# Register columns of the attention output added by two short matmuls in PSUM, in place of a GpSimd addition

## The edit

GpSimd's stage `registers` and its semaphore `of_ready` are gone. In `c2` the tails are transposed first. Behind the transpose of each half c a matmul adds into its first five columns: the weights are the tails `on[0:TT, 1, 0:P]` (105 rows, 128 columns, f32), and what is moved is five columns of the identity, those at rows 64c + 36 to 64c + 40. `project` waits for ScalarE's copy.

```diff
@@ second phase, GpSimd
-            def registers(n, k, half):
-
-                pool.wait_ge(s["of_copied"], n + 1)
-                pool.sem_inc(s["pool_turn"], 1)
-                main, tails = (of[k % 2][:, at:at + KC * w].rearrange("p (c t) -> p c t", c=KC) for at, w in ((0, P), (OFT, GAP)))
-                pool.tensor_tensor(main[:, :, 0:REG], main[:, :, 0:REG], tails[:, :, TAIL:QTAIL], ALU.add).then_inc(s["of_ready"], 1)
-
-            run_steps(pool, [(1, B, values), (3, B, biased), (3, B, registers), (0, B, negate)], 0, *LOOP, NSTEP, 4)
+            run_steps(pool, [(1, B, values), (3, B, biased), (0, B, negate)], 0, *LOOP, NSTEP, 4)
@@ second phase, TensorE
             def c2(n, k, half):
 
                 pe.wait_ge(s["on_ready"], 2 * n + 2)
+                pe.transpose(pX[:, 0, OFT:OFT + TT], on[0:TT, 1, 0:P], ident[0:TT, 0:TT])
                 for c in range(KC):
                     pe.transpose(pX[:, 0, c * P:(c + 1) * P], on[:, 0, c * P:(c + 1) * P], ident)
-                mm = pe.transpose(pX[:, 0, OFT:OFT + TT], on[0:TT, 1, 0:P], ident[0:TT, 0:TT])
+
+                    mm = pe.matmul(pX[:, 0, c * P:c * P + REG], on[0:TT, 1, 0:P], ident[0:TT, GAP * c + TAIL:GAP * c + QTAIL],
+                                   start=False, stop=True, skip_group_check=True)
                 mm.then_inc(s["c2_done"], 1)
@@
                     if part < 2:
-                        pe.wait_ge(s["of_ready"], n + 1)
+                        pe.wait_ge(s["of_copied"], n + 1)
```

More of the change, by code:

```diff
@@ L951, in second_phase @@
         names = ("set_up dve_set_up a_done a_max mh_ready mt_done mt_evac b_done b_clear e_ready pv_done os_ready c1_done rd_ready on_ready "
-                 "c2_done of_copied of_ready vm_set vm_ready pool_turn f_done hb_ready out_ready pe_turn").split()
+                 "c2_done of_copied vm_set vm_ready pool_turn f_done hb_ready out_ready pe_turn").split()
         s = {n: sem(n) for n in names}
```

## The program it belongs to

```python
def masked_attn(tok_mask):
    key_mask = jnp.concatenate([jnp.ones((Bx, REG), bool), tok_mask], axis=1)
    l = jnp.where(key_mask[:, None, None, :], logits, -jnp.inf)
    a = jax.nn.softmax(l, axis=-1)
    return jnp.einsum('bhqk,bkhd->bqhd', a, v)
x_pos = masked_attn(pos)
x_neg = masked_attn(~pos)
reg_out = (x_pos[:, :REG] + x_neg[:, :REG]) * 0.5
tok_out = jnp.where(pos[:, :, None, None], x_pos[:, REG:], x_neg[:, REG:])
out = jnp.concatenate([reg_out, tok_out], axis=1).reshape(Bx, Nx, Cx)
return out @ W_proj + b_proj
```

## Baseline

| | before |
|---|---|
| time, median of 3 (lowest, highest) | 619.62 us (618.3, 620.17) |
| the profiled execution: time, span | 620.52 us, 618.7 us |
| PE busy | 563.4 us, 91% of the span |
| DVE busy | 417.7 us, 68% |
| ACT busy | 331.9 us, 54% |
| POOL busy | 139.5 us, 23% |
| PE busy from 420 to 460 us | 37.55 of 40 us, granted clock 1.00 |
| chain that ended last, by engine | PE 75%, DVE 9%, ACT 5%, issue 5%, POOL 2% |

### Profiler output for the unedited kernel

One profiled execution on the slowest core, in us unless ns is written; L12 is line 12 of the kernel. 1 busy time (PEld: TensorE's weight loads), 2 busy tenths in 40 slices (PEclk: granted clock), 3 DMA queues, 4 the chain that ended last, 5 costly groups with the idle time before them and its releaser, 6 DMA issues.

```text
span 618.7 us, 24466 instructions
## 1 busy us (share of the span) xinstructions
PE 563.4 (91%) x8641; PEld 385.4 (62%) x8641; DVE 417.7 (68%) x1084; ACT 331.9 (54%) x859; POOL 139.5 (23%) x348
## 2 busy tenths in 40 slices
PE   4767899999999999978997999999999999999995
PEld 3655677777776777656774655555555555555552
DVE  0246778888888888873155677777777777777731
ACT  0015355656565565553325566666667666666671
POOL 4010111221121122310202133223322233322320
PEclk9978999999999999998997699999999999999997
DMA  7741155444554533469211132233322233322100
GB/s 229 210 141 48 54 94 87 96 89 105 103 98 96 117 73 72 108 143 122 42 15 27 49 89 83 81 92 91 84 68 78 80 91 87 83 84 77 57 25 23
DMA packets 67370, 53.94 MB, mean 87 GB/s; under 512 B 44568, under 2 KB 56728, under 8 KB 67320
## 3 DMA queue, kind: packets, MB, share of 16 engines
q1 hardware_dynamic: 67320, 53.27, 36.8%
HBM read 30.19 MB, written 18.19 MB: 78 GB/s over the span
## 4 chain that ended last, share of the span: by engine, by line
PE 75%; DVE 9%; ACT 5%; issue 5%; POOL 2%; DMA 2%; SPq 1%; DVEq 0%; POOLq 0%; ACTq 0%
PE pO L1227 13%; PE pP L484 11%; PE pB L1175 9%; PE pX L1280 9%; PE pX L1244 3%; PE pP L454 3%; PE pV L484 3%; PE pS L484 3%; PE pB L167 3%; PE pO L167 3%; PE pT L491 3%; ACT of L1330 2%; PE pX L1258 2%; PE pA L1175 2%; DVE x L800 2%
## 5 line engine op out<-in xcount | busy, mean ns | idle before, releaser
L1396 DVE TENSOR_REDUCE mx<-pA 128x3 f32<-128x492 f32 x256 | 159.4, 664 | 77.9 <-PE pA L1175 77.7
L1336 ACT ACTIVATE em<-pB 128x507 f32<-128x507 f32 x256 | 142.0, 592 | 34.7 <-PE pB L1175 34.4
L1175 PE MATMUL pB<-early 51*64 51x169 f16 (+1 forms) x1536 | 92.3, 243 | 5.7 <-DVE mx L1396 2.2
L1175 PE MATMUL pA<-early 50*64 50x164 f16 (+1 forms) x1536 | 90.2, 241 | 0.0
L1227 PE MATMUL pO<-em,vm 128*32 128x169 f32 (+1 forms) x2048 | 81.6, 322 | 0.0
L1175 PEld LDWEIGHTS pB<-early 51*64 51x64 f16 (+1 forms) x1536 | 55.8, 104 | 38.9 <-issue 30.2
L1280 PE MATMUL pX<-wp,of 128*128 128x256 f32 (+2 forms) x256 | 56.4, 413 | 12.7 <-POOL of L1044 12.7
L484 PE MATMUL pP<-x2t,wqk 128*128 128x328 f16 x384 | 59.9, 306 | 4.2 <-DVE x2t L848 2.7
L1227 PEld LDWEIGHTS pO<-em,vm 128*32 128x32 f32 (+1 forms) x2048 | 40.9, 109 | 31.5 <-issue 24.8
L1175 PEld LDWEIGHTS pA<-early 50*64 50x64 f16 (+1 forms) x1536 | 52.5, 105 | 1.7 <-issue 1.7
L484 PEld LDWEIGHTS pP<-x2t,wqk 128*128 128x128 f16 x384 | 35.7, 98 | 25.4 <-issue 5.5
(11 more groups left out here) (174 smaller groups left out, 1004.5 us busy)
## 6 DMA issues: line engine op xcount, KB each, us to landing
q_stack<-qhl SPq DMA_DIRECT2D x64, 84.5 KB, 3.5
k_stack<-khl SPq DMA_DIRECT2D x64, 82.0 KB, 5.1
early<-k_stack SPq DMA_DIRECT2D x64, 82.0 KB
early<-q_stack SPq DMA_DIRECT2D x56, 89.8 KB
vall<-x2t SPq DMA_DIRECT2D x15, 328.0 KB, 4.8
out<-ot SPq DMA_DIRECT2D x16, 256.0 KB
early<-xt SPq DMA_DIRECT2D x9, 384.0 KB, 3.7
h<-txt SPq DMA_DIRECT2D x16, 184.0 KB
```

What stands on the lines that cost most here:

```text
L1175: mm = pe.matmul(bank[c][GAP * m:GAP * m + w, u * rw:(u + 1) * rw], left[k][at:at + rows, slot * lw + c0:slot * lw + c0 + w], right[k][at: ...
L1336: nc.scalar.activation(em[:, i, :], pB[i % 2][:, 0:3 * TQ], ACT.Exp).then_inc(s["e_ready"], 1)
L1396: dve.tensor_reduce(mx[k % 2][:, 3 * first:3 * first + 3], pA[first % 2][:, 0:3 * T].rearrange("p (u t) -> p u t", t=T), AX_X, ALU.max).th ...
```

## Expected

The prediction took TensorE to set the second phase's pace: 13.1 us added by the matmuls less 11.2 us of removed wait made 1.9 us slower, 621.5 us, with a range from 614.5 to 630.

## On the chip

Slower: a run takes 1.9% more time than it did.

The kernel became slower: 631.08 us (630.77 to 632.06) against 619.62 us, a ratio of 1.0191 with a 95% interval of 1.0171 to 1.0211. The profiled span went from 618.7 to 629.1 us.

A forecast was written before the change was run, and what follows sets the result against it.

The forecast's parts named there:

- TensorE sets the pace, and the projection's wait behind GpSimd goes: Second phase: TensorE stands once an item, at the projection behind GpSimd's addition, 12.7 us over 31 stops, 0.41 us each.
- Of the 0.40 us a sooner projection brings, 0.35 are kept: Projection without GpSimd: it may start 0.40 us sooner, 0.35 us an item counted as kept, 11.2 us removed over 32.
- close: After the sooner projection: ScalarE's exponential for the next sets' bank comes close, so 0.35 us an item is counted as kept.
- Two short matmuls cost 0.41 us an item: Added matmuls on TensorE's chain: four new 128-column loads and short passes cost 0.41 us an item, 13.1 us in all.
- two bare loads: New matmuls' weight loads: of four, two hide behind the transposes and two stand bare, 0.22 us an item.
- four short passes: New matmuls' five-column passes: four an item, estimated at some 0.03 us each.
- The transposition that lost the cover of its load: Second transposition on TensorE: its own load is no longer covered, 0.07 us an item.
- dearest case: New matmuls: if all four loads stand at their full 193 ns, 0.77 us an item, a time near 633 us.

## Afterwards

### Why the prediction was wrong

The measured outcome, 11.5 us slower (631.08 us against 619.62), has one main cause: the two matmuls cost about 0.30 us on every item (one of 32 sequences) on the path that sets the pace, and the removal of GpSimd gives almost nothing back. With the two matmuls alone, GpSimd's addition kept, the kernel took 629.75 us (ratio 1.0175); with GpSimd's wait taken away alone, it took 616.23 us (0.9957). The forecast was 621.5 us, with 630 as its upper end: 13.1 us for the matmuls less 11.2 us for the wait.

**TensorE sets the pace, and the projection's wait behind GpSimd goes.** Right. The idle time ahead of the projection (the multiplication by the output weights) fell from 12.7 to 1.0 us, and PE's stretch from the end of `c2`, the transpositions ahead of it, to the projection went from 1.03 to 0.63 us on each item.

**Of the 0.40 us a sooner projection brings, 0.35 are kept.** This is the step that failed. Measured, 0.06 us an item were kept (8.55 us an item before, 8.49 with only the wait removed), and over the run some 2.4 us of the forecast 11.2. Whoever looks only at the stage that waits sees a saving; but another stage soon behind it waits too. An item's logits are computed in eight sets. Behind the projection come sets 0 and 1 of the next step, and set 1 needs the buffer of `pB` that the exponential of set 7 frees. ScalarE works through one queue: the copy of `pX`, set 6's exponential, two copies of `pO`, set 7's exponential. In the changed kernel that exponential ends 1.84 us behind the start of the copy (449.30 less 447.46), and PE's set 1 starts 0.30 us later still. Both the path over GpSimd and this one begin at the end of the transpositions, so the second one was there before, covered by the first: on odd items set 1 started 0.32 us behind the exponential (444.19 against 443.87) and had 0.02 us to gain, on even ones 0.38 and 0.48 us in turn, and so 0.08 and 0.18 to gain. The mean of these is 0.08 us, beside the 0.06 measured. The forecast named this exponential, but took it to be "close" without subtracting the two times; the rows for that were in the trace of the kernel before. The Trainium skill says, in TensorE: Matmul & The Clock Gate, section "Architectural detail: the array is 16× 32×32, not 1× 128×128", that ScalarE's queue is strictly first in, first out. The traces agree: with one copy of `pO` left out of that queue, set 7's exponential came 0.27 us sooner, an item took 8.52 in place of 8.78 us and the kernel 622.43 us, while a maximum on VectorE shortened by 0.38 us (0.66 to 0.28) left the item at 8.78 us.

**Two short matmuls cost 0.41 us an item.** The kind of cost was right, the size too large: 0.30 us by the chain of waits (`c2` took 0.47 us before and 0.76 after), and 0.28 us by the pace with the matmuls alone. Each matmul has two records with two loads of 128 columns, as forecast. The forecast put 0.22 us on two bare loads and 0.12 us on four short passes; the four records with all their loads take 0.24 us. The transposition that lost the cover of its load pays 0.06 us, beside 0.07 forecast. The price of a bare load was taken from how the recorded length of a load grows from 36 to 128 columns, and that length is not a price: a load of 128 columns is recorded at 143 ns ahead of a transposition and at 193 ahead of the projection, and the new ones at 200 ns, where two of them with their passes take 0.12 us. The Trainium skill, in TensorE: Matmul & The Clock Gate, section "LDWEIGHTS (loading the stationary operand)", gives a load as columns / 1.2 ns, about 107 ns for 128 columns; as an estimate by it, four bare loads would be 0.43 us. The trace does not agree, with 0.24 us for the loads and the passes together; whether a load is shorter here or partly hidden, no run separates. On the sum this error went the other way: 32 x (0.41 - 0.30) = 3.5 us too much, which hid part of the failed step.

**What the sum left out: the pipeline's filling.** It had no term for the clock at the start of the second phase. From the first to the fifth item the changed kernel lost 3.47 us, where four items at the steady loss of 0.23 us make 0.92. The other 2.55 us lie where TensorE's clock was low for longer. Read in slices of 4 us of the trace, the granted clock was 0.50 from 336 to 348 us and 0.70 in the next slice before the change; in the changed kernel it was 0.50 from 336 to 356 us. Worked out from the slices, TensorE stood at the lower level (1.2 GHz) for 17.0 us before and 23.9 us after, with the return to 2.4 GHz at about 350.4 and 356.6 us. Those 6.2 us at half the clock can cost up to 3.1 us, an estimate that the 2.55 us fit. All four traces of kernels with the new matmuls have 20.5 to 23.9 us at the lower level and 37.1 to 38.6 us for these items; both without them have 17.0 and 17.1 us, and 34.5 to 35.1. This is one trace of each kernel, and why the matmuls would hold the clock down longer was not tested.

With the measured sizes the sum is 32 x (0.30 - 0.06) + 2.5 = 10.2 us, beside 10.4 us in the spans; the 2.5 us are taken from the same two traces, so this is an account of the loss and no second test of it. The forecast's dearest case, near 633 us with all four loads at their full 193 ns, lies close to the measured time, but by another mechanism: the matmuls were cheaper than assumed there, and the saving was missing, so its closeness is luck.

### What to carry to other kernels

- A wait can cover a second one that begins at the same event. Before a removed wait is booked as saved, follow each of the next waits of the engine that sets the pace back to the common event, and subtract: no more is kept than the smallest slack of them, here 0.02 to 0.18 us, in the mean 0.08, of 0.40.
- Work moved from an idle engine (GpSimd, 23% busy) onto the one that sets the pace (TensorE, 91%) is paid on every item, here 0.30 us, even if it is a five-column matmul; taking the work and its wait off GpSimd gave 2.4 us in all.
- If such a wait is to be shortened, the queue that holds the next stage has to be shortened with it. With one copy of `pO` left out of the changed kernel, ScalarE's 0.26 us of copy were worth 0.26 us an item.

### What the runs showed of the hardware

- A matmul of 105 rows x 128 f32 columns of weights with five moving columns takes 0.12 us of TensorE's path in steady work at a granted clock of 1.00 (2.4 GHz), though its two loads are recorded at about 0.2 us each; a recorded load time isn't its price.
- From the end of ScalarE's exponential to the start of a matmul that waits for it, 0.29 to 0.30 us passed in each trace where this was the last wait (449.30 to 449.60, 508.98 to 509.28). The chain of waits has 0.20 us of it as "issue" (at 449.40) and names no releaser.
- Near the start of the second phase TensorE's granted clock stood at 0.50 (1.2 GHz) for 17.0 and 17.1 us in the two kernels without the new matmuls and for 20.5 to 23.9 us in the four with them, in one trace of each.
